# Key biases of the last attention: wide products for single-column ones, scattered small products, and the bias added with the row maximum

**Profile.** The page is one execution under the profiler, slowest core; times in us unless marked ns, Lnnn a source line. Parts: engine busy times, 40 slices in busy tenths (PEclk is TensorE's granted clock), DMA queues, the critical chain, the costliest instruction groups (busy, mean ns, idle before and its releaser), DMA issues. The chain is left out here.

```text
span 2422.8 us, 35034 instructions
## 1 busy us (share of the span) xinstructions
PE 2193.0 (91%) x12166; PEld 1825.6 (75%) x12166; DVE 1545.7 (64%) x3132; ACT 1124.6 (46%) x3300; POOL 330.9 (14%) x429
## 2 busy tenths in 40 slices
PE   4999999999999999998899999999999598799733
PEld 3888888888778877887788898888897477557521
DVE  5666666666744455677466466466467698847599
ACT  4565655665522225662345345345454326634233
POOL 1222222222210000000012002002010120001100
PEclk9999999999999998999899999999999799879876
DMA  4100110010031100000110011001000300001000
GB/s 157 44 19 27 44 44 19 27 45 18 1 117 52 51 2 1 0 27 1 62 44 18 24 39 35 28 18 36 18 1 1 122 22 35 18 18 37 1 1 35
DMA packets 26165, 79.33 MB, mean 33 GB/s; under 512 B 3488, under 2 KB 9376, under 8 KB 20640
## 3 DMA queue, kind: packets, MB, share of 16 engines
q1 hardware_dynamic: 26016, 77.31, 9.3%
HBM read 75.20 MB, written 2.10 MB: 32 GB/s over the span
## 5 line engine op out<-in xcount | busy, mean ns | idle before, releaser
L57 PE MATMUL banks<-m_nT_hi,o_wide_hi 128*128 128x256 f32 (+1 forms) x800 | 264.4, 330 | 6.0 <-DVE o_wide_lo L2096 4.5
L58 PE MATMUL banks<-m_nT_lo,o_wide_hi 128*128 128x256 f32 (+1 forms) x800 | 257.7, 322 | 0.0
L59 PE MATMUL banks<-m_nT_hi,o_wide_lo 128*128 128x256 f32 (+1 forms) x800 | 257.6, 322 | 0.0
L57 PEld LDWEIGHTS banks<-m_nT_hi,o_wide_hi 128*128 128x128 f32 x800 | 151.4, 189 | 22.2 <-DVE o_wide_lo L2096 4.8
L58 PEld LDWEIGHTS banks<-m_nT_lo,o_wide_hi 128*128 128x128 f32 x800 | 151.6, 190 | 15.0
L59 PEld LDWEIGHTS banks<-m_nT_hi,o_wide_lo 128*128 128x128 f32 x800 | 151.2, 189 | 13.3
L1989 ACT ACTIVATE o_wide_hi<-banks 128x1024 fp32r<-128x1024 f32 x64 | 65.8, 1028 | 142.4 <-PE banks L1860 142.4
L656 ACT ACTIVATE a_probs<-a_probs,a_neg_max 128x128 f32<-128x128 f32 x256 | 99.8, 391 | 55.5 <-DVE a_neg_max L775 55.5
L2081 DVE TENSOR_TENSOR o_wide_lo<-banks,o_wide_hi 128x1024 fp32r<-128x1024 f32 x64 | 78.3, 1224 | 68.9 <-ACT o_wide_hi L1989 68.9
L1961 ACT ACTIVATE a_probs<-banks,a_neg_max 128x256 f32<-128x256 f32 x256 | 117.7, 478 | 9.7 <-DVE a_neg_max L2049 9.7
L57 PE MATMUL banks<-a_w_o_hi,a_oT_hi 128*128 128x512 f32 x288 | 115.3, 400 | 4.4 <-DVE a_oT_lo L1483 2.5
(11 more groups left out here) (472 smaller groups left out, 6422.2 us busy)
## 6 DMA issues: line engine op xcount, KB each, us to landing
o_raw<-in_L_xattn_Wq SPq DMA_DIRECT2D x16, 1024.0 KB, 5.0
o_raw_o<-in_L_xattn_Wo SPq DMA_DIRECT2D x16, 1024.0 KB, 4.9
o_raw<-in_L_ffn_Wgu SPq DMA_DIRECT2D x7, 1024.0 KB, 4.9
o_raw_kv<-in_L_xattn_Wkv SPq DMA_DIRECT2D x12, 512.0 KB, 5.6
l_weights<-in_L_ffn_gate_up SPq DMA_DIRECT2D x22, 256.0 KB, 5.9
f_raw_d<-in_L_ffn_Wd SPq DMA_DIRECT2D x7, 512.0 KB, 3.6
l_weights<-in_L_ffn_down SPq DMA_DIRECT2D x11, 256.0 KB, 3.2
m_x<-in_x SPq DMA_DIRECT2D x1, 2048.0 KB, 8.5
```

Source lines behind the costliest of these rows:

```text
L57: pe.matmul(out, sh, mh, start=first, stop=False)
L58: pe.matmul(out, sh, ml, start=False, stop=False)
L59: return pe.matmul(out, sl, mh, start=False, stop=last)
```

**Old kernel.**

- median of 3 runs: 2427.85 us (2419.33 to 2430.11)
- profiled execution, its own time: 2424.57 us
- its span in the profile: 2422.8 us
- TensorE matmul busy: 2193.0 us, 91% of the span
- VectorE busy: 1545.7 us, 64%
- ScalarE busy: 1124.6 us, 46%
- mean granted TensorE clock: 0.95

**Reference program.**

```python
# L3_xattn: text = layernorm(x), features = ctx_4096 (8 x 128 x 512)
Q = jnp.einsum('btx,dx->btd', text, Wq) + bq
K = jnp.einsum('bpx,dx->bpd', features, Wk) + bk
scale = 1.0 / jnp.sqrt(jnp.asarray(K.shape[-1], K.dtype))
scores = jnp.einsum('btd,bpd->btp', Q, K) * scale
attn = jax.nn.softmax(scores, axis=-1)
attended = jnp.einsum('btp,bpd->btd', attn, features)
```

**Modification.**

- The bias that both sides share is computed from a product that GpSimd now makes in the middle of its weight scaling, and TensorE's part of it moves ahead of the quantisation's exchange (`cross_out(U)`).
- The single-column products for `key_weights` stand between the products of the combined weight, one after each; those for `side_bias` stand before the first block and after each of the others.
- ScalarE spreads `key_weights` over 128 columns (4 activations); four products of 512 columns then give the key biases of half the context, the same in every partition. They replace 16 single-column products per half. The second half's product now runs beside the down products, in the place of the second late block of the context side.
- ScalarE's copies of bias terms, context side and key biases come after all of its `shift_s` and `shift_up`.
- In the attention the transposes to a row, its copy and the product with ones go. VectorE adds the key bias and takes the maximum in one `tensor_tensor_reduce`, which writes the scores to SBUF; the exponential reads them there. TensorE turns the probabilities of a tile before it makes the next tile's scores, and ScalarE copies them before the next exponential.

```diff
     L3.side = (M.weights[:, third, :], M.weights[:, second, :])
-    L3.LATE = 2
+    L3.LATE = 1
+    spread = M.weights[:, 21, :].rearrange("p (k n) -> p k n", k=KC)
     L3.features = [M.weights[:, slot, :] for slot in (9, 10, 11, 12, 22, 23, 0, 1)]
...
     L3.both_biases = S.sb("both_biases", [P, 1])
-    L3.key_bias = S.sb("key_bias", [P, NB])
+    L3.key_bias = (S.sb("key_bias", [P, HALF])[:], M.weights[:, 21, :])
...
     MADE = M.bank[2:6]
-    LATE_MADE = M.bank[6:8]
-    TURNED_W = [M.bank[i] for i in (0, 1, 2, 3, 7, 4, 5, 0)]
-    SMALL = M.bank[7]
-    OF_SIDE, OF_KEYS, OF_BOTH, KEY_BIAS = slice(0, KC), slice(KC, 2 * KC), slice(2 * KC, 2 * KC + 1), slice(16, 16 + NB)
+    LATE_MADE = M.bank[6:7]
+    TURNED_W = [M.bank[i] for i in (0, 1, 2, 3, 4, 5, 0, 1)]
+    SMALL = KEY_MADE = M.bank[7]
+    OF_SIDE, OF_KEYS, OF_BOTH = slice(0, KC), slice(KC, 2 * KC), slice(2 * KC, 2 * KC + 1)
 
...
         i, c = t // KC, t % KC
-        if t == 2 * KC - 1:
-            pe.wait_ge(L3.w_copied, 1)
+        if t >= KC + 2:
+            pe.wait_ge(L3.w_copied, t - KC - 1)
         for k in range(KC):
...
             last = pe.matmul(MADE[c], wk[:, k, tile_of(c)], wq[:, k, :], start=k == 0, stop=k == KC - 1)
+            if k < KC - 1:
+                key_weight(pe, c, k)
         last.then_inc(L3.m_made, 1)
+        key_weight(pe, c, KC - 1)
+        if c:
+            side_bias(pe, c)
 
...
 
-    def bias_terms(pe):
-        wq, wk = L3.w_by_d
-        pe.wait_ge(L3.bias_loaded, 16)
+    def both_biases(pe):
         pe.wait_ge(L3.ones_made, 1)
         pe.wait_ge(L3.product_made, 1)
-        for c in range(KC):
-            for k in range(KC):
-                pe.matmul(SMALL[:, c:c + 1], wq[:, k, tile_of(c)], L3.bias[:, 1, k:k + 1], start=k == 0, stop=k == KC - 1)
-        for c in range(KC):
-            for k in range(KC):
-                pe.matmul(SMALL[:, KC + c:KC + c + 1], wk[:, k, tile_of(c)], L3.bias[:, 0, k:k + 1],
-                          start=k == 0, stop=k == KC - 1)
         for k in range(KC):
-            last = pe.matmul(SMALL[:, OF_BOTH], L3.ones[:], L3.bias_product[:, k:k + 1], start=k == 0, stop=k == KC - 1)
-        last.then_inc(L3.small_made, 1)
+            pe.matmul(SMALL[:, OF_BOTH], L3.ones[:], L3.bias_product[:, k:k + 1], start=k == 0, stop=k == KC - 1)
+
+    def side_bias(pe, c):
+        if c == 0:
+            pe.wait_ge(L3.bias_loaded, 16)
+            pe.wait_ge(L3.w_copied, KC)
+        for k in range(KC):
+            last = pe.matmul(SMALL[:, c:c + 1], L3.w_by_d[0][:, k, tile_of(c)], L3.bias[:, 1, k:k + 1],
+                             start=k == 0, stop=k == KC - 1)
+        if c == KC - 1:
+            last.then_inc(L3.small_made, 1)
+
+    def key_weight(pe, c, k):
+        pe.matmul(SMALL[:, KC + c:KC + c + 1], L3.w_by_d[1][:, k, tile_of(c)], L3.bias[:, 0, k:k + 1],
+                  start=k == 0, stop=k == KC - 1)
 
...
         act.activation(L3.both_biases[:], SMALL[:, OF_BOTH], ACT.Copy, scale=SCALE).then_inc(L3.small_copied, 1)
+        act.wait_ge(L3.small_copied, 3)
+        for k in range(KC):
+            act.activation(spread[:, k, :], L3.ones[:], ACT.Copy, scale=L3.key_weights[:, k:k + 1]).then_inc(L3.spread_made, 1)
 
...
     def key_biases(pe, half):
-        pe.wait_ge(L3.small_copied, 3)
+        pe.wait_ge(L3.spread_made, KC)
         pe.wait_ge(L3.ctx_loaded[half], 16)
-        for b in range(4 * half, 4 * half + 4):
-            for k in range(KC):
-                last = pe.matmul(SMALL[:, 16 + b:17 + b], L3.cT[half][:, k, tile_of(b % 4)], L3.key_weights[:, k:k + 1],
-                                 start=k == 0, stop=k == KC - 1)
+        for k in range(KC):
+            last = pe.matmul(KEY_MADE, spread[:, k, :], L3.cT[half][:, k, :], start=k == 0, stop=k == KC - 1)
         last.then_inc(L3.key_made, 1)
 
-    def copy_key_biases(act):
-        act.wait_ge(L3.key_made, 2)
-        act.activation(L3.key_bias[:], SMALL[:, KEY_BIAS], ACT.Identity, scale=SCALE,
+    def copy_key_biases(act, half):
+        act.wait_ge(L3.key_made, half + 1)
+        act.activation(L3.key_bias[half], KEY_MADE, ACT.Identity, scale=SCALE,
                        bias=L3.both_biases[:]).then_inc(L3.key_copied, 1)
...
                     scale_back(pool, s, W, weights[:, slots_of(k), :], k, k % 2)
-                pool.wait_ge(L3.bias_loaded, 16)
-                pool.tensor_tensor(L3.bias_product[:], L3.bias[:, 0, :], L3.bias[:, 1, :], ALU.mult).then_inc(L3.product_made, 1)
+                    if k == FIRST_DOWN // 2:
+                        pool.wait_ge(L3.bias_loaded, 16)
+                        pool.tensor_tensor(L3.bias_product[:], L3.bias[:, 0, :], L3.bias[:, 1, :],
+                                           ALU.mult).then_inc(L3.product_made, 1)
 
...
                 pe.wait_ge(L3.w_loaded, 32)
-                for t in range(2 * KC - 1):
+                for t in range(KC + 2):
                     if t == 2:
                         pe.wait_ge(s.peaked, 2 * (UNITS - 1))
-                    if t == KC + 1:
+                    if t == KC:
                         pe.wait_ge(s.peaked, 2 * UNITS)
                     L3.turn_weights(pe, t)
+                L3.both_of(pe)
                 cross_out(U)
                 cross_back(U)
-                L3.turn_weights(pe, 2 * KC - 1)
+                for t in range(KC + 2, 2 * KC):
+                    L3.turn_weights(pe, t)
                 cross_out(SG)
                 cross_back(SG)
+                L3.side_bias_of(pe, 0)
                 for c in range(KC):
                     L3.combine(pe, c)
-                L3.bias_terms(pe)
-                for half in range(2):
-                    L3.key_biases(pe, half)
-                    for c in range(KC if half == 0 else KC - L3.LATE):
-                        L3.context_side(pe, half, c)
+                for c in range(KC):
+                    L3.context_side(pe, 0, c)
+                L3.key_biases(pe, 0)
+                for c in range(KC - L3.LATE):
+                    L3.context_side(pe, 1, c)
                 cross_out(O)
...
                         shift_up(c + 2)
-                    if 2 <= c < KC + 2:
-                        L3.copy_combined(act, c - 2)
-                    if c == KC + 2:
-                        L3.copy_bias_terms(act)
-                    if c >= KC + 4:
-                        L3.copy_context_side(act, c - KC - 4)
-                for n in range(C2 - KC - 4, 2 * KC - L3.LATE):
+                    if 3 <= c < KC + 3:
+                        L3.copy_combined(act, c - 3)
+                L3.copy_bias_terms(act)
+                for n in range(KC):
                     L3.copy_context_side(act, n)
-                L3.copy_key_biases(act)
+                L3.copy_key_biases(act, 0)
+                for n in range(KC, 2 * KC - L3.LATE):
+                    L3.copy_context_side(act, n)
 
...
                     turn(j + 1)
-                if j < L3.LATE:
-                    L3.context_side(pe, 1, KC - L3.LATE + j)
+                if j == 0:
+                    L3.context_side(pe, 1, KC - 1)
+                if j == 1:
+                    L3.key_biases(pe, 1)
                 product(j, 0)
...
                     hi_w(j + 1)
-                if j < L3.LATE:
-                    L3.copy_context_side(act, 2 * KC - L3.LATE + j)
+                if j == 0:
+                    L3.copy_context_side(act, 2 * KC - 1)
+                if j == 1:
+                    L3.copy_key_biases(act, 1)
             shift_o(1, 0)
...
+    scores = S.sb("scores", [P, 2, P])
...
             else:
-                pe.wait_ge(s.exped, b - 1)
-            if b == 0:
-                pe.wait_ge(s.row_made, 1)
+                pe.wait_ge(s.max_ready, b - 1)
             G = L3.side[b // 4]
             for k in range(KC):
-                pe.matmul(SCORES[b % 2][:, 0:P], nT[:, b, tile_of(k)], G[:, k, tile_of(b % 4)], start=k == 0, stop=False)
-            pe.matmul(SCORES[b % 2][:, 0:P], L3.ones[0:1, :], key_row[:, tile_of(b)], start=False, stop=True
-                      ).then_inc(s.scored, 1)
+                last = pe.matmul(SCORES[b % 2][:, 0:P], nT[:, b, tile_of(k)], G[:, k, tile_of(b % 4)],
+                                 start=k == 0, stop=k == KC - 1)
+            last.then_inc(s.scored, 1)
 
...
         turn_x(1)
-        pe.wait_ge(M.ffn2_added, NB)
-        for b in range(NB):
-            last = pe.transpose(KEY_ROW[:, b // 4, tile_of(b % 4)], L3.key_bias[:, b:b + 1], M.ident[:])
-        last.then_inc(s.keys_turned, 1)
         score(0)
...
                 turn_x(b + 2)
+            if b == 0:
+                pe.wait_ge(M.ffn2_added, NB)
+            turn_p(b)
             if b + 1 < NB:
                 score(b + 1)
-            turn_p(b)
             weigh(b)
...
                 act.wait_ge(s.inverted, b - 1)
-            act.activation(probs[:, b % 2, :], SCORES[b % 2][:, 0:P], ACT.Exp, bias=neg_max[:, b % 2:b % 2 + 1],
```

(47 more changed lines are left out.)

**Forecast.** Between gate/up and down products TensorE was taken to end last, so work leaving it leaves the time. About 16 us early plus 8 us in the attention made 24 us: 2404 us, between 2393 and 2417 in 8 of 10 cases.

**After the run.** The edit saved 1.7% of the run time.

| | before | after |
|---|---|---|
| median | 2423.66 us (4 runs) | 2382.90 us (4 runs, 2380.71 to 2388.13) |
| profiled execution, its own time | 2424.57 us | 2380.71 us |
| combined weight to the exchange ahead of the down products ("context stretch") | 73.41 us | 49.64 us |
| from there to VectorE's add of tile 4 of the down product | 83.02 us | 82.64 us |
| from there to VectorE's last attention add ("attention stretch") | 44.53 us | 27.91 us |

The ratio is 0.9833, with a 95% interval of 0.9801 to 0.9865: faster by 40.8 us. Stretches are taken from start to start of the named instructions. The four differences, 23.8, 0.4, 16.6 and 0.2 us, add up to 40.9.

A forecast was written before the change was run, and what follows sets the result against it.

The forecast's parts named there:

- TensorE's wait for GpSimd's bias product, less 1 us for the shared bias moved ahead: Early part: 4.70 us of TensorE idling goes, 4.7 us gained; the earlier shared bias may delay the exchange 1 us.
- narrow products scattered: Early part: side-bias and key-weight runs of 6.50 and 6.96 us drop to 0.14 us a record, saving 4.5 us.
- key biases as wide products, context products at the full clock: Early part: wide key biases, one half moved beside the down products, save 4.6 us; context products give 3 us back.
- row of key biases in the attention: Before the attention's first scores: transposes and row copy go, 2.99 us of waiting and 1.01 us of copy; 4 us.
- loop of the attention: Attention tiles: most of TensorE's 1.15 us wait closes, product with ones goes; 0.6 us for each of 8 tiles, 4.8 us.
- cut for overlap with the stages behind: Attention: its 4 and 4.8 us were taken as 8 us in all, since the stages behind overlap.
- The other side: Context stretch: narrow products among wide ones keep the clock at half, adding some 28 us, ending at about 2432 us.

**Why the prediction was wrong.**

The direction held, but 24 us were forecast and 40.8 came, so that the time, 2382.9 us, lies below the range that began at 2393. Of the 21 us by which 2404 missed, 4 are the kernel before, from whose median of 2427.85 us the sum was taken and which came out at 2423.66 with one run more; the rest is the gain. Two of its terms were far too small, and a third held in its stretch but hardly reached the time.

The context stretch runs from the first product of the combined weight to the exchange ahead of the down products, the attention stretch from VectorE's add of tile 4 of the down product to its last attention add. They became 23.8 and 16.6 us shorter. "Narrow" products have a single column.

| term | forecast | measured in its stretch | how |
|---|---|---|---|
| TensorE's wait for GpSimd's bias product, less 1 us for the shared bias moved ahead | 3.7 us | 12.4 us | context stretch of the changed kernel with the narrow products in one run behind the combined weight: 66.3 with the wait put back, 53.9 without |
| narrow products scattered | 4.5 us | 4.2 us, of which 1.0 us was left by the add of tile 4 | 53.9 against 49.6 with them scattered; behind the exchange the scattered order took 3.3 us more |
| key biases as wide products, context products at the full clock | 7.6 us | 7.2 us | what is left to the 73.4 of before; not run alone |
| row of key biases in the attention | 4 us | 3.3 us | attention stretch 44.5 before, 41.2 with the loop's old orders and the product with ones but the row taken ready-made and the first maximum taken earlier |
| loop of the attention | 4.8 us | 13.3 us | 41.2 as in the row above, 27.9 in the changed kernel |
| cut for overlap with the stages behind | -0.8 us | none | the stretches behind are as long as before, within 0.4 us |

**The loop** was the first miss. The prediction took "0.6 us for each of 8 tiles" from TensorE's wait of 1.15 us ahead of one product, as if the wait were all that could close. The measured cause is the order of two instructions on ScalarE, and its size is that of a ring. Before, ScalarE took the next tile's exponential before it copied this tile's probabilities. That exponential needs the next maximum, which on VectorE stands behind the add, the statistics and a normalisation, and the add needs the last product of TensorE; the product needs the copy. So all of it ran once per tile, one after the other, in 3.8 to 4.3 us. With only these two lines put back into the changed kernel the attention stretch rose from 27.9 to 41.0 us and the kernel to 2396.02 us. The changed order closes the same ring over two tiles, in 5.12 us. Little was left for any order to give: in these two tiles VectorE was busy 4.68 us and TensorE 4.97. The Trainium skill (TensorE: Matmul & The Clock Gate, section "Architectural detail: the array is 16× 32×32, not 1× 128×128") says that ScalarE and VectorE take their queues strictly in order; the trace agrees: with the two lines put back, the copy starts 0.40 us after the exponential that it does not need, at 2241.89 us, though its input was ready at 2239.55. The product with ones, which the prediction also counted into the loop, was worth little there: put back under the old order it added 0.4 us for 8 tiles, as it ran inside the wait.

**The wait** was the second. The prediction saw TensorE idle for 4.70 us ahead of GpSimd's bias product and took off 4.7. The slow narrow products behind it, 0.2 us a record, it priced apart from the wait, and it looked to scattering to bring the clock up. With the narrow products in one run, putting the wait back cost 12.4 us: 4.7 for itself, 1.3 for the shared bias, and 6.3 because TensorE went on at half its clock. Without the wait, the same run of 64 narrow records took 8.6 us against 13.7. Before, the granted clock was 0.50 to 0.54 for 28 us behind the wait. The section "What's actually happening" of the same page of the Trainium skill says that the throttled clock is the default and that activity lifts it; the trace agrees in both levels, 0.50 and 1.00, and in that idle time goes ahead of the fall. Idle time did not decide it alone: with the narrow products in one run and no wait the clock fell too, in the second half of that run (0.68), and behind the exchange, after 2.1 us of idle time in both, it fell with the products scattered and stayed at 1.00 with them in one run. Why it did so there stays open. That moving the shared bias ahead of the exchange would delay it by 1 us did not happen: its products took 1.02 us there, and TensorE still waited 1.41 us behind them.

**Scattering** looked right and was so only in its own stretch. It shortened the context stretch by 4.2 us, but with the narrow products in one run the kernel took 2383.06 us against 2382.90, since the granted clock behind the exchange was 0.74 and 0.58 with the products scattered and 1.00 with them in one run.

**The other side** in the prediction, narrow products among the wide ones that hold the clock at half, was wrong: scattered, they left the granted clock at 1.00 from 2087.6 to 2133 us, the end of the stretch, and one record cost about 0.11 us.

**The main cause** of the gain, then, is two-fold: 13.1 us are ScalarE's order in the attention, and 12.4 us are TensorE's wait for a product of 4 columns with the half clock behind it, as measured with the narrow products in one run. Not run by themselves were the clock's part of the context stretch, the wide key biases, and TensorE's new order in the attention. With the wait put back the clock shows as 0.21 us a narrow record against 0.11.

**What to carry to other kernels.**

Before pricing a wait inside a loop, follow the chain from one product back to the same product of the tile before: if it closes over one tile, its whole length is the period, and one reordering on an in-order engine that makes it close over two tiles is worth up to half of it, as far as the work of the busiest engine allows (here 4.32 us a tile became 2.56, with TensorE busy for 97% of it). Work taken out of a wait was worth next to nothing here. Price a TensorE wait with the granted clock of the stretch behind it, not by its own length alone. When an edit shortens one stretch, read the next one too before counting the gain: here 3.3 of 4.2 us were lost right behind. Of narrow products, those behind wide ones ran at 0.11 us a record and those behind a wait at 0.21.

**What the runs showed of the hardware that was not expected.**

A single-column float32 product shows as two records, and the time of a record follows the granted clock: 0.11 us at 1.00 (3.50 us for 32) and 0.21 us at 0.50 (6.82 us for 32, start to start). Behind 16 us of wide products, 32 such records ran at a granted clock of 1.00, and only within the next 32 did it fall; behind a wait of 4.70 us and the 8 records of the shared bias all 64 ran at half. Set in twos or eights between wide products they did not bring it down.

Idle time of one length did not always bring the clock down: behind the exchange TensorE waited 2.15 us in the changed kernel and 2.14 us with the narrow products in one run, and over the 5 us that began 5 us after the exchange it was granted 0.58 and 1.00.
